# Setting up the stacks on two engines, two PSUM buffers for the first maxima, and three operations one slot up

**Profile.** The page is one execution under the profiler, slowest core; times in us unless marked ns, Lnnn a source line. Parts: engine busy times, 40 slices in busy tenths (PEclk is TensorE's granted clock), DMA queues, the critical chain, the costliest instruction groups (busy, mean ns, idle before and its releaser), DMA issues.

```text
span 328.9 us, 7564 instructions
## 1 busy us (share of the span) xinstructions
PE 236.8 (72%) x2978; PEld 185.9 (57%) x2978; DVE 210.7 (64%) x329; ACT 155.9 (47%) x308; POOL 144.9 (44%) x221
## 2 busy tenths in 40 slices
PE   3322467789679798779877898787878597874733
PEld 1101333556556686567656666666776496774632
DVE  7835745354578857686767775777586537583560
ACT  2132124563777747556645853585357435502100
POOL 8000301500726635653757283728233913937531
PEclk9755555795999979999999997999799969997896
DMA  5267203624434524152335333420101030010101
GB/s 186 79 192 194 74 16 96 166 76 123 135 91 127 154 57 116 52 152 79 113 85 163 77 85 86 122 86 7 52 3 35 2 98 3 0 34 1 32 4 32
DMA packets 33003, 27.03 MB, mean 82 GB/s; under 512 B 3158, under 2 KB 30662, under 8 KB 32966
## 3 DMA queue, kind: packets, MB, share of 16 engines
q1 hardware_dynamic: 32262, 25.94, 28.4%
q10 hardware_dynamic: 704, 0.59, 0.6%
HBM read 11.51 MB, written 2.12 MB: 41 GB/s over the span
## 4 chain that ended last, share of the span: by engine, by line
PE 26%; POOL 25%; issue 23%; DVE 14%; ACT 7%; SPq 3%; DMA 1%; POOLq 1%; ACTq 0%; DVEq 0%
DVE negm L853 5%; PE ps_tok L583 4%; PE ps_prep L565 4%; POOL o L452 3%; POOL onehot L476 3%; POOL x L465 2%; POOL tg L462 2%; PE ps_s L608 2%; POOL tg L470 2%; DVE prod L887 2%; DVE kst L837 2%; PE ps_a L515 2%; PE ps_l L608 2%; SPq L252 2%; PE ps_prep L554 2%
## 5 line engine op out<-in xcount | busy, mean ns | idle before, releaser
L853 DVE TENSOR_REDUCE negm<-ps_a 128x8 f32<-128x1024 f32 x64 | 78.1, 1220 | 49.8 <-PE ps_a L515 49.8
L735 ACT ACTIVATE probs<-ps_b 128x1024 f32<-128x1024 f32 x64 | 65.3, 1021 | 57.5 <-PE ps_b L496 57.5
L515 PE MATMUL ps_a<-kst,qst 62*128 62x128 bf16 x512 | 28.3, 237 | 14.4 <-DVE negm L853 14.4
L583 PE MATMUL ps_tok<-probs,vpad 128*32 128x128 f32 x1024 | 33.5, 286 | 3.3 <-DVE y L957 3.2
L583 PEld LDWEIGHTS ps_tok<-probs,vpad 128*32 128x32 f32 x1024 | 29.1, 116 | 9.7 <-issue 9.0
L608 PE MATMUL ps_l<-kv,onehot 128*128 128x128 f32 x192 | 29.3, 292 | 6.9 <-DVE prod L887 6.1
L565 PE MATMUL ps_prep<-wrest,cT 128*128 128x256 f32 x64 | 20.8, 453 | 14.4 <-ACT vpad L809 14.0
L608 PEld LDWEIGHTS ps_l<-kv,onehot 128*128 128x128 f32 x192 | 25.6, 203 | 9.0 <-DVE prod L887 7.5
L515 PEld LDWEIGHTS ps_a<-kst,qst 62*128 62x128 bf16 x512 | 18.7, 103 | 18.3 <-DVE negm L853 14.4
L496 PE MATMUL ps_b<-qst,kst 64*128 64x128 bf16 x512 | 27.1, 229 | 2.6 <-ACT probs L735 2.4
L608 PE MATMUL ps_s<-kv,onehot 128*128 128x128 f32 x192 | 28.4, 286 | 0.3
(11 more groups left out here) (107 smaller groups left out, 496.4 us busy)
## 6 DMA issues: line engine op xcount, KB each, us to landing
qst<-q SPq DMA_DIRECT2D x48, 128.0 KB, 2.4
kst<-k SPq DMA_DIRECT2D x48, 128.0 KB
xT<-in_xT_dram SPq DMA_DIRECT2D x8, 256.0 KB, 3.4
cT<-in_ctxT_dram SPq DMA_DIRECT2D x8, 256.0 KB, 3.0
cg<-in_ctx_dram SPq DMA_DIRECT2D x8, 256.0 KB, 4.2
xres<-in_x_dram SPq DMA_DIRECT2D x8, 256.0 KB, 4.6
out_dram<-outg SPq DMA_DIRECT2D x8, 256.0 KB, 2.6
idxb<-idx_scr SPq DMA_DIRECT2D x8, 128.0 KB, 3.4
```

What stands on the lines that cost most here:

```text
L515: last = nc.tensor.matmul(ps_a[:, 512 * e + (t % 4) * P:512 * e + (t % 4 + 1) * P], qst[p][rows, t, at:at + S], kst[p][rows, t, at:at + S] ...
L583: last = nc.tensor.matmul(ps_tok[32 * k:32 * k + 32, 2 * P * i + P * c:2 * P * i + P * (c + 1)], vpad[g % 2][:, b % GROUP, 2 * (4 * c + k) ...
L735: act.activation(probs[b % 3][:, 1024 * c:1024 * (c + 1)], ps_b[:, :], ACT.Exp, scale=SCALE).then_inc(exp_ok, 1)
L853: nc.vector.tensor_reduce(negm[j % 2][:, b % 2, :, 4 * c:4 * c + 4], ps_a[:, :].rearrange("p (e t k) -> p e t k", e=2, t=4), AX.X, ALU.max ...
```

**Starting point.**

| | before |
|---|---|
| median of 3 runs | 330.72 us (326.46 to 332.63) |
| the profiled execution's own time | 330.82 us |
| its span | 328.9 us |
| TensorE matmuls busy | 236.8 us (72%) |
| VectorE busy | 210.7 us (64%) |
| ScalarE busy | 155.9 us (47%) |
| GpSimd busy | 144.9 us (44%) |
| mean granted TensorE clock | 0.867 |
| chain that ended last, by engine | PE 26%, POOL 25%, issue 23%, DVE 14%, ACT 7% |

**Reference program.**

```python
def layer0(q, k, v, mask, ...):
    qh, kh, vh = heads(q @ Wq.T + bq), heads(k @ Wk.T + bk), heads(v @ Wv.T + bv)
    attn = einsum('bhqd,bhkd->bhqk', qh, kh) / sqrt(8)
    attn = where(mask == 0, -1e9, attn)
    out = einsum('bhqk,bhkd->bhqd', softmax(attn), vh)
    x = out @ Wo.T + bo + q
    return layernorm(x) * ln_gamma + ln_beta

def layer1(x, ctx, idx, ...):
    q = split(rmsnorm(x, gamma_q) @ Wq.T)
    k, v = split(rmsnorm(ctx, gamma_kv) @ Wk.T), split(rmsnorm(ctx, gamma_kv) @ Wv.T)
    w = square(relu(einsum('bhqd,bhkd->bhqk', q, k) / sqrt(8)))
    w = where(abs(pos - idx) <= 1, w, 0)
    return x + merge((w / max(w.sum(-1), 1e-6)) @ v) @ Wo.T
```

**Modification.** GpSimd sets stacks 1 (at its start) and 2 (slot -3); VectorE sets stack 0 alone, with the mask work between its two memsets. The loads of x and of the weights swap places, and the constant rows of stack 0 are written in slot -15. Score chunks 1, 3, 5 and 7 go to `ps_b` instead of `ps_a`, so chunk i < 8 waits for the maxima up to chunk i-2; the first transposed scores wait for all eight. GpSimd splits maxima in slots u = 3 and 7 instead of 4 and 0 of the next, and adds the residual's bias at u = 0 instead of 2. ScalarE copies V at u = 2 instead of 3. VectorE does `normalise` ahead of the addition that makes `outg`.

```diff
@@ -172,8 +172,8 @@
         wqk_in, wrest_in, vec_in, gb_in, rows_loaded = [sem(n) for n in ("wqk_in", "wrest_in", "vec_in", "gb_in", "rows_loaded")]
         mask_in, idx_ld_in, masks_ok, idx32_ok = [sem(n) for n in ("mask_in", "idx_ld_in", "masks_ok", "idx32_ok")]
         keep_wr, mrow_wr, idx_wr = sem("keep_wr"), sem("mrow_wr"), sem("idx_wr")
-        ones_ok, setup_ok, vpad_ok, stack_ok, keep0_in, keep0_ok = [sem(n) for n in (
-            "ones_ok", "setup_ok", "vpad_ok", "stack_ok", "keep0_in", "keep0_ok")]
+        ones_ok, setup_ok, vpad_ok, stack0_ok, stack_ok, keep0_in, keep0_ok = [sem(n) for n in (
+            "ones_ok", "setup_ok", "vpad_ok", "stack0_ok", "stack_ok", "keep0_in", "keep0_ok")]
         ones_in = sems("ones_in", 3)
         wt_ok, bv_ok, c0_ps, c0_ok = sem("wt_ok"), sem("bv_ok"), sem("c0_ps"), sem("c0_ok")
         x_in, c_in, cg_in, xres_in = sems("x_in", 2), sems("c_in", 3), sems("cg_in", 2), sems("xres_in", 2)
@@ -200,6 +200,9 @@
 
         Q_COPIES, K_COPIES = 6, 7
 
+        def max_bank(i):
+            return ps_b if i < 2 * LEAD and i % 2 else ps_a
+
         def is_group(g):
             return 0 <= g < NG
 
@@ -244,8 +247,10 @@
             def stack_free(g):
                 if g >= 3:
                     sp.wait_ge(b_ps, 8 * (g - 2))
+                elif g >= 1:
+                    sp.wait_ge(stack_ok, 2 * g)
                 else:
-                    sp.wait_ge(stack_ok, 2 * (g + 1))
+                    sp.wait_ge(stack0_ok, 2)
 
             def stack_term(stack, term, rows, landed):
                 for r in rows:
@@ -272,14 +277,11 @@
                     row = HALF * e + M_ROW
                     sp.dma_start(qst[g % 3][row:row + 2, :, at:at + 2 * S], mTs[j % 2][2 * T * e:2 * T * (e + 1), :]).then_inc(m_st[j % 2], 16)
 
+            load_x(0)
             sp.dma_start(wqk[:, :, :], w_qk).then_inc(wqk_in, 16)
-            load_x(0)
             load_c(0)
             sp.dma_start(mask0[:, :], flat_of(mask, 0).to_broadcast([P, GT])).then_inc(keep0_in, 16)
             sp.dma_start(mask_ld[:, :], mask).then_inc(mask_in, 16)
-            sp.wait_ge(ones_ok, 1)
-            stack_free(0)
-            constant_rows(0)
             load_x(1)
             load_c(1)
             sp.dma_start(idx_ld[:, :], idx).then_inc(idx_ld_in, 16)
@@ -297,10 +299,11 @@
                         stack_q(g, 0)
                     if at == 1:
                         if g == 0:
+                            sp.wait_ge(ones_ok, 1)
                             sp.wait_ge(mrow_wr, 16)
                             sp.wait_ge(keep_wr, 16)
                             load_keep(1)
-                        elif g < 3:
+                        if g < 3:
                             constant_rows(g)
                         sp.wait_ge(q_mid, g + 1)
                         stack_q(g, 1)
@@ -366,6 +369,8 @@
             alone(pool.memset(minus1[:, :], -1.0))
             alone(pool.memset(rms_eps[:, :], RMS_EPS))
             alone(pool.memset(ln_eps[:, :], LN_EPS))
+            pool.memset(qst[1][:, :, :], 0.0).then_inc(stack_ok, 1)
+            pool.memset(kst[1][:, :, :], 1.0).then_inc(stack_ok, 1)
             for i in range(2):
                 alone(pool.memset(vpad[i][:, :, :, :].rearrange("p b h c -> p (b h c)"), 0.0))
                 for e in range(2):
@@ -387,8 +392,12 @@
                     if at == 4 and g >= 2:
                         pool.wait_ge(k_mid, g + 1)
                         pool.tensor_tensor(k3[:, 2, :], kf[:, :], k3[:, 1, :], ALU.subtract).then_inc(k_lo, 1)
-                if u == 0 or u == 4:
-                    j = 2 * G + 1 + u // 4
+                if n == -3:
+                    pool.memset(qst[2][:, :, :], 0.0).then_inc(stack_ok, 1)
+                    pool.memset(kst[2][:, :, :], 1.0).then_inc(stack_ok, 1)
+
+                if u == 3 or u == 7:
+                    j = 2 * G + 2 + u // 4
                     if 0 <= j < NP:
                         i = j % 2
                         pool.wait_ge(a_max, 4 * (j + 1))
@@ -397,7 +406,7 @@
                         pool.wait_ge(m_hi, j + 1)
                         pool.tensor_tensor(mcat[i][:, :, :, 1, :], negm[i][:, :, :, :], mcat[i][:, :, :, 0, :], ALU.subtract).then_inc(m_lo, 1)
 
-                if u == 2 and is_group(G - 1):
+                if u == 0 and is_group(G - 1):
                     g = G - 1
                     pool.wait_ge(xres_in[g % 2], 16 * (g // 2 + 1))
                     if g == 0:
@@ -489,6 +498,8 @@
                 p, at = (b // GROUP) % 3, (b % GROUP) * S
                 if c == 0:
                     pe.wait_ge(m_st[(b // 2) % 2], 32 * (b // 4 + 1))
+                if i == 0:
+                    pe.wait_ge(a_max, 2 * LEAD)
                 need(pe, exp_ok, i)
                 for t in range(4 * c, 4 * c + 4):
                     for e in range(2):
@@ -508,11 +519,12 @@
                         pe.wait_ge(ones_in[g], 16)
                     pe.wait_ge(q_st[p], 16 * Q_COPIES * (g // 3 + 1))
                     pe.wait_ge(k_st[p], 16 * K_COPIES * (g // 3 + 1))
-                need(pe, a_max, i)
+                need(pe, a_max, i - 1 if i < 2 * LEAD else i)
+                bank = max_bank(i)
                 for t in range(4 * c, 4 * c + 4):
                     for e in range(2):
                         rows = slice(HALF * e, HALF * e + A_ROWS)
-                        last = nc.tensor.matmul(ps_a[:, 512 * e + (t % 4) * P:512 * e + (t % 4 + 1) * P],
+                        last = nc.tensor.matmul(bank[:, 512 * e + (t % 4) * P:512 * e + (t % 4 + 1) * P],
                                                 qst[p][rows, t, at:at + S], kst[p][rows, t, at:at + S], start=True, stop=True)
                 last.then_inc(a_ps, 1)
 
@@ -797,7 +809,7 @@
                     act.wait_ge(onT_ps, G)
                     need(act, wo_ps, G - 1)
                     act.activation(onT[:, :], ps_tok[:, :], ACT.Copy).then_inc(onT_ok, 1)
-                if u == 3 and is_group(G + 1):
+                if u == 2 and is_group(G + 1):
                     g = G + 1
                     if g == 0:
                         act.wait_ge(vpad_ok, 1)
@@ -832,12 +844,11 @@
 
         @block.vector
         def _(dve):
-            for p in range(2):
-                nc.vector.memset(qst[p][:, :, :], 0.0).then_inc(stack_ok, 1)
-                nc.vector.memset(kst[p][:, :, :], 1.0).then_inc(stack_ok, 1)
+            nc.vector.memset(qst[0][:, :, :], 0.0).then_inc(stack0_ok, 1)
             dve.wait_ge(mask_in, 16)
             nc.vector.tensor_scalar(keep32[:, :], mask_ld[:, :], 0.0, None, ALU.not_equal)
             nc.vector.tensor_scalar(mrow32[:, :], mask_ld[:, :], 0.0, MASKED / SCALE, ALU.is_equal, ALU.mult).then_inc(masks_ok, 1)
+            nc.vector.memset(kst[0][:, :, :], 1.0).then_inc(stack0_ok, 1)
             dve.wait_ge(keep0_in, 16)
             nc.vector.tensor_scalar(keepb[0][:, :], mask0[:, :], 0.0, None, ALU.not_equal).then_inc(keep0_ok, 1)
             dve.wait_ge(vec_in, 16)
@@ -850,7 +861,7 @@
                 dve.wait_ge(a_ps, i + 1)
                 if c == 0 and b % 2 == 0:
                     need(dve, m_lo, j - 1)
-                nc.vector.tensor_reduce(negm[j % 2][:, b % 2, :, 4 * c:4 * c + 4], ps_a[:, :].rearrange("p (e t k) -> p e t k", e=2, t=4),
+                nc.vector.tensor_reduce(negm[j % 2][:, b % 2, :, 4 * c:4 * c + 4], max_bank(i)[:, :].rearrange("p (e t k) -> p e t k", e=2, t=4),
                                         AX.X, ALU.max, negate=True).then_inc(a_max, 1)
 
             def normalise(j):
@@ -893,8 +904,6 @@
                 G, u = n // 8, n % 8
                 maxima(n + 2 * LEAD)
                 if n == -8:
-                    nc.vector.memset(qst[2][:, :, :], 0.0).then_inc(stack_ok, 1)
-                    nc.vector.memset(kst[2][:, :, :], 1.0).then_inc(stack_ok, 1)
                     dve.wait_ge(idx_ld_in, 16)
                     nc.vector.tensor_scalar(idx32[:, :], idx_ld[:, :], -2.0, 130.0, ALU.max, ALU.min).then_inc(idx32_ok, 1)
                 if n == -6:
@@ -926,6 +935,8 @@
                     if at == 3 and g < 2:
                         dve.wait_ge(k_mid, g + 1)
                         nc.vector.tensor_tensor(k3[:, 2, :], kf[:, :], k3[:, 1, :], ALU.subtract).then_inc(k_lo, 1)
+                if u == 1 and is_group(G - 1):
+                    normalise(2 * (G - 1) + 1)
                 if u == 1 and is_group(G - 3):
                     g = G - 3
                     dve.wait_ge(wo1_ps, g + 1)
@@ -934,8 +945,6 @@
                         dve.wait_ge(out_stored[g % 2], 16 * (g // 2))
                     nc.vector.tensor_tensor(outg[g % 2][:, :, :], ps_s[:, :].rearrange("p (b n) -> p b n", b=GROUP), x1[g % 2][:, :, :],
                                             ALU.add).then_inc(out_ok, 1)
-                if u == 1 and is_group(G - 1):
-                    normalise(2 * (G - 1) + 1)
                 if (u == 1 or u == 2) and is_group(G - 2):
```

**Effect.** The kernel now needs 8.1% less time.

The changed kernel takes 303.25 us (median of 4 runs, 301.18 to 305.03); the kernel before took 329.6 us in the same comparison. The ratio is 0.9193, 95% interval 0.9135 to 0.9252: faster by 26.4 us, or 8%. The profiled execution took 303.84 us, with a span of 302.0 us. Executions of one kernel can differ by over 2% with nothing changed, so where a run has times in two clusters its lower ones are compared.

What follows compares the result with a forecast made beforehand. The prediction took one chain to bound the start, with no engine full, and TensorE, often idle, to carry most of the later work. 330.7 less 10 (start) less 8 (steady part) gave 312.7; it predicted 313 us, range 304 to 321.

Steps and rivals of the forecast that it cites:

- two terms of the sum: Gains subtracted from 330.7 us: 10 us at the start and 8 us in the steady part.
- a gain of 8 us: Steady part: of TensorE's 21.8 us of waits for V's copy and split maxima, 8 us gained, the rest returning elsewhere.
- The start: Chain up to the first transposed scores: these start at about 40 us instead of 50.08, 10 us gained.
- The copies into the first stack move up by 4.3 us: Start: two of four memsets leave VectorE, kst0 ends near 9.5 us, everything up to the stack copies comes 4.3 us earlier.
- the 40 us forecast: Start: the first transposed scores were put at about 40 us instead of 50.08.
- The two memsets of slot -8 leave the chain: Start: two VectorE memsets, 6.1 us with their gaps, no longer stand in the chain.
- GpSimd's crs becomes the limit, ending near 32.7 us: Start: behind the memsets, cg's load, some 4.3 us earlier, and GpSimd's crs limit; crs ends near 32.7 instead of 37.06 us.
- The second PSUM buffer: Start: with two PSUM buffers the remaining maxima run back to back; no separate size given.
- the third maxima only began after those memsets: Kernel before, start: third maxima waited for slot -8's memsets, V and two kv projections queued behind; now these overlap crs's wait.
- The reverse case: Steady loop bound by GpSimd's chain: splits stall, waits return plus 2 us a group, start's 10 us lost; about 333 us.

**Why the prediction was wrong.**

The direction was right and the waits that the forecast named did go; two terms of the sum were mis-sized in opposite directions, so their errors partly cancelled. 313 us were forecast, with 304 to 321 as the range, and 303.25 were measured.

**The main cause is the pair of moves in the steady loop: the earlier split of the maxima and the earlier copy of V.** With both put back, and all else as changed, the kernel takes 324.1 us: they bring 20.9 of the 26.4 us. Before, TensorE waited 10.0 us in all for the split maxima and 11.8 us for the copy of V. The forecast counted a gain of 8 us for them, a little over 1 us a group, because GpSimd and VectorE feed the same loop and 13.8 of the 21.8 us would come back in other waits. That is the step that failed: too much was allowed for the return. Of the 20.7 us of these two waits that went between slots 4 and 60, 8.9 us came back. At full clock a group took 31.31 us before and takes 28.84 us now, 2.47 us less. From slot 0 to slot 60 the kernel gained 22.9 us, 14.6 us of it as less idle time of TensorE; the other 8.3 us are clock, for which the forecast had no term.

**What came back.** Mostly the wait for y (the attention output plus the residual, added by VectorE): 6.5 of the 8.9 us; 1.1 us are for o on GpSimd and 1.3 for outg on VectorE. For each move the question was what else holds TensorE at that point.
- The split stood at the end of slot 0, behind the one-hot rows that nothing there needed. With the split alone put back the kernel takes 316.1 us, and the wait for y stays at 9.7 us: this move brought none of it. At full clock a group takes 1.81 us more with it back, about the wait of 1.7 us a group before.
- The copy of V stood behind an exponential of slot 3, whose scores TensorE itself had just made: before, those scores started at 144.53 us and TensorE, behind its own scores, stood idle for 1.96 us until 147.11. With the copy a slot earlier this is gone, but VectorE then works without a gap, as its timeline in the changed kernel shows (126 to 137 us):

```profile
130.60 0.56 DVE L887 TENSOR_TENSOR prod<-ps_s,q 128x384 f32<-128x384 f32 x1
131.16 1.23 DVE L864 TENSOR_REDUCE negm<-ps_a 128x8 f32<-128x1024 f32 x1
132.31 1.74 DVE L955 TENSOR_REDUCE s<-prod 128x192 f32<-128x1536 f32 x1
134.08 0.36 DVE L958 SCALAR_TENSOR_TENSOR w<-s 128x192 f32<-128x192 f32 x1
134.36 0.68 DVE L966 TENSOR_TENSOR y<-ps_tok,xb 128x512 f32<-128x512 f32 x1
```

  Before, VectorE stood idle for 0.70 us ahead of y, for TensorE's product; now y is behind 3.8 us of VectorE's own work (130.60 to 134.36 us), and TensorE waits up to 1.6 us for it instead of 0.3. With the copy of V alone put back the kernel takes 312.85 us, and the wait for y falls from 9.7 to 2.9 us (1.6 of either in the last group, where it stood before the change too). At full clock a group takes 0.79 us more with it back, of a wait of 2.0 us. VectorE is the next limit of slots 1 to 3.

**The start: 10 us forecast, 5.6 measured.** This term was too large; its steps are to be told apart.
- "The copies into the first stack move up by 4.3 us" did not happen: they began at 14.58 us instead of 14.79. The forecast took the mask to be there in time for the memset of kst0 to end near 9.5 us. The mask arrived at 8.75 us, the two short operations on it lasted until 10.28, 1.3 us of it because GpSimd's memset of kst1 held the first of them (0.15 us long before), and the memset began only at 11.08 and took 3.47 us. With that memset put ahead of the mask work the copies begin at 11.21 us and the first transposed scores at 40.85 us instead of 44.48: near the 40 us forecast.
- "The two memsets of slot -8 leave the chain" was right. With them alone back on VectorE the first transposed scores start at 49.56 us, 5.1 us later. In the whole time their share is not settled: that kernel took 303.5 to 310.4 us.
- "GpSimd's crs becomes the limit, ending near 32.7 us" was not so. It ended at 36.30 us, while TensorE was busy with the first kv projection until 36.92. On the chain stood the load of cg, issued at 29.23 us and landed at 32.97, then ScalarE's work on cg and its copy of V behind that, for which TensorE waited until 34.85.
- The second PSUM buffer was not run by itself. From the transposes of the first split maxima to the first transposed scores, the stretch in which the forecast had the remaining maxima run back to back, both kernels took 4.6 us (45.49 to 50.08 before, 39.87 to 44.48 after), so it brought nothing there. Ahead of it the order of the maxima did help: with the two memsets back on VectorE the first kv projection still started at 38.21 us, where it was 40.48 before, but the early split then held crs back and 1.8 us of that were lost again. So what is left of the 5.6 us can't be put down to the buffer by subtraction.
- The forecast read that in the kernel before the third maxima only began after those memsets; it was the second, at 35.81 us.

**The reverse case** (the earlier splits stall GpSimd on maxima that are just being made, the removed waits come back in full and 2 us a group on top, 333 us) did not come about. GpSimd did stand idle longer for the maxima ahead of the split, 44.7 us in all instead of 26.7, but TensorE did not wait for the split any more, and 1.1 us longer for o. The 333 us are 330.7 less the 10 us of the start plus 12; with the start's gain lost too, as the forecast says, it would be 343. Putting the bias addition and normalise back where they were gives 301.3 us: those two reorderings neither cost nor bring anything that can be measured.

**The end** returned 1.6 us of the lead, and this is clock. The 24 matmuls of the last 14 us kept TensorE busy for 4.34 us before, at a granted clock of 0.80, and for 6.12 us in the changed kernel, at 0.53. The longest wait there, 6.0 us for tn, the layer norm of the last group, is the same in both kernels.

**The clock.** The same matmuls kept TensorE busy for 236.8 us before and 229.3 us after, so the granted clock helped as well. Before, the group from slot 40 to 48 was at 0.95 and took 32.73 us, against 31.32 us at 1.00 for the one before it. In the loop this goes with the two moves: in the traces of all four kernels that have both, no group from slot 24 to 56 was under 1.00, and in those of the three that lack one or both, two or three of the four groups were at 0.89 to 0.95. Each is one execution, and why the chip granted more isn't shown. Outside that stretch the clock also differs between executions of like kernels, and the four runs of the changed kernel spread over 0.881 to 0.95 and 305.03 to 301.18 us.

**What to carry to other kernels.**

- A wait that is behind work which its consumer does not need, on an engine that runs in program order, is worth about its whole length if the next thing that could hold that point has slack. Ask it for each wait: look at the engine that comes next in the same stretch, and see whether it is idle there (VectorE idled 0.70 us ahead of y) or not. Don't take one discount for all.
- Before a difference between two profiles is put down to a wait, look for the same wait in the other profile, in a window that covers the same work, and compare the busy time of the same matmuls: here 1.6 us of the end were clock, and the long wait beside them was in both.
- Before work is put behind a load, find the load's arrival in the trace, under the queue that it stands in, and not from its issue: here 16 KB issued at 2.59 us arrived at 8.75.
- Work moved off the first chain pays only up to the next thing in it; what remains on it (here one memset of 3.47 us) is to be placed ahead of the wait.

**What the runs showed of the hardware.**

**A VectorE operation stood still while GpSimd set memory.** The same 32x128 operation on the mask took 0.15 us before (at 13.59 us) and 1.47 us in the changed kernel (from 8.75 to 10.22 us); in the kernel that sets kst0 ahead of the mask work it took 1.79 us (8.41 to 10.20). Both times it ended just as GpSimd's memset of kst1 did (6.63 plus 3.51, 10.14 us; 6.62 plus 3.51, 10.13 us). In the traces of all seven kernels with the change, the variants included, it began between 8.41 and 8.90 us, as the mask arrived, took 1.30 to 1.79 us, and ended between 10.20 and 10.22 us each time. VectorE's own memset of kst0 ran beside GpSimd's memsets in its usual 3.47 us. The Trainium skill, in "SBUF — State Buffer", section "Who interferes with whom", says that VectorE's `tensor_scalar` can enter a mode in which it contends with GpSimd for a shared pair of ports, and that whichever comes second is blocked for the whole instruction of the first. The trace agrees: a `tensor_scalar` of 0.15 us was held for 1.3 us and let go at the end of the memset. In the kernel before, where it took 0.15 us, GpSimd was idle. GpSimd's next memset, which starts as the mask work runs, took 1.95 us in the changed kernel, where the same one took 1.81 before. The kernel was not run with only this overlap removed.

**GpSimd's memset of qst is twice as long as VectorE's.** VectorE set a query stack in 1.76 us, as 2,048 elements of uint32 a partition; GpSimd took 3.51 us for it, as 4,096 of bf16. For kst (bf16 ones on both) the times are 3.47 and 3.51 us. The Trainium skill, in "VectorE: DVE Perf Modes", section "Zero memsets can be issued as uint32 (trn2)", describes this form for a memset of zero on VectorE; the rows of both kernels agree with it, with about 0.85 us a thousand elements on either engine. What the longer one costs isn't shown: the memset of kst1, which held VectorE's mask work to 10.14 us, starts behind it.

**The record of the clock and the matmuls can disagree.** With kst0 set ahead of the mask work the record of the granted clock reads 1.00 from 20 to 40 us, and with the copy of V put back it does too; in the changed kernel it reads 0.57 there. In all three traces four matmuls of the kv projection took 2.07 to 2.08 us, and in the loop, at 1.00, they took 1.13 us. So in this stretch the matmuls tell the level, and the mean granted clock of those two executions is too high; such means are to be compared with that in mind.
